# A recommendation tower on one core: table 0's load behind the row numbers, the turn of tile 2 ahead of gram 3, the last cast in two parts

### What is the reference?

```python
e = jnp.stack([tbl_0[ids[:, 0]], ..., tbl_25[ids[:, 25]]], axis=1)
all_emb = jnp.concatenate([bottom_output[:, None, :], e], axis=1)      # 512 x 27 x 128
gram = jnp.einsum('bfd,bgd->bfg', all_emb, all_emb)
z = gram[:, _TRIU_I, _TRIU_J].reshape(512, -1)                         # 351 pairs
h = jnp.concatenate([z, r_bottom_output], axis=1)
h = jnp.maximum(h @ W_top1 + b_top1, 0.0)                              # 479 -> 512
h = jnp.maximum(h @ W_top2 + b_top2, 0.0)                              # 512 -> 256
y = h @ W_top3
```

### What does the change do?

ScalarE issues the load of table 0 behind its computation of `minus_row` instead of ahead of it. In the list of work, for the last tile alone, the turn and bias of tile 2 stand ahead of the first half of gram 3 and layer 2 of tile 2 stands ahead of the second half. The cast of the last half of `z_hi` is made in two parts, of 3 and 4 chunks, and layer 1 waits for the second part only at its fourth chunk.

```diff
+Z_FIRST = 3
...
     for t in range(1, TILES):
-        items += [gram[t][0], turn[t - 1], bias[t - 1], bottom[t], gram[t][1], layer2[t - 1]]
+        if t == LAST:
+            items += [turn[t - 1], bias[t - 1], gram[t][0], bottom[t], layer2[t - 1], gram[t][1]]
+        else:
+            items += [gram[t][0], turn[t - 1], bias[t - 1], bottom[t], gram[t][1], layer2[t - 1]]
...
-            load_table(act, 0)
             act.wait_ge(row_number_ready, 1)
             nc.scalar.mul(minus_row[:], row_number[:], -1.0).then_inc(minus_row_ready, 1)
+            load_table(act, 0)
             act.wait_ge(minus_row_ready, 1)
...
-                    nc.scalar.copy(round_of(z_hi[:, t % 2], r), z[:, :, :, r]).then_inc(z_hi_ready, 1)
+                    if (t, r) == (LAST, ROUNDS - 1):
+                        nc.scalar.copy(round_of(z_hi[:, t % 2], r)[:, 0:Z_FIRST], z[:, 0:Z_FIRST, :, r]).then_inc(z_hi_first_ready, 1)
+                        nc.scalar.copy(round_of(z_hi[:, t % 2], r)[:, Z_FIRST:Z_CHUNKS],
+                                       z[:, Z_FIRST:Z_CHUNKS, :, r]).then_inc(z_hi_ready, 1)
+                    else:
+                        nc.scalar.copy(round_of(z_hi[:, t % 2], r), z[:, :, :, r]).then_inc(z_hi_ready, 1)
...
-                    pe.wait_ge(z_hi_ready, ROUNDS * (t + 1))
+                    if t == LAST:
+                        pe.wait_ge(z_hi_ready, ROUNDS * t + 1)
+                        pe.wait_ge(z_hi_first_ready, 1)
+                    else:
+                        pe.wait_ge(z_hi_ready, ROUNDS * (t + 1))
                     for g in range(Z_CHUNKS):
+                        if t == LAST and g == Z_FIRST:
+                            pe.wait_ge(z_hi_ready, ROUNDS * (t + 1))
```

More of the change, by code:

```diff
@@ L259, in build @@
         z_hi_ready = sem("z_hi_ready")
+        z_hi_first_ready = sem("z_hi_first_ready")
         z_lo_ready = sem("z_lo_ready")
```

### What did one profiled run look like?

One profiled execution on the slowest core, in us unless ns is written; L12 is line 12 of the kernel. 1 busy time (PEld: TensorE's weight loads), 2 busy tenths in 40 slices (PEclk: granted clock), 3 DMA queues, 4 the chain that ended last, 5 costly groups with the idle time before them and its releaser, 6 DMA issues.

```text
span 116.7 us, 3696 instructions
## 1 busy us (share of the span) xinstructions
PE 101.2 (87%) x1533; PEld 81.7 (70%) x1533; DVE 83.8 (72%) x220; ACT 79.1 (68%) x155; POOL 70.7 (61%) x78
## 2 busy tenths in 40 slices
PE   5999999699898979969749999989997796896992
PEld 5999876466585747656648977867766685695981
DVE  2089999999999999876599595970659504768141
ACT  3199799999999999996693776840568303792130
POOL 2367777776777678777777777777777760000000
PEclk9999999999999999999999999999999999999999
DMA  2999999999999651992211222122222110000000
GB/s 37 287 273 300 266 251 238 218 245 242 220 295 376 239 140 45 263 313 59 63 46 45 60 55 53 45 51 66 55 51 66 46 45 22 6 6 8 0 0 1
DMA packets 6766, 14.87 MB, mean 127 GB/s; under 512 B 1943, under 2 KB 2584, under 8 KB 6749
## 3 DMA queue, kind: packets, MB, share of 16 engines
q1 hardware_dynamic: 4354, 9.53, 31.0%
q0 software_dynamic: 2240, 4.59, 15.5%
q10 hardware_dynamic: 154, 0.51, 1.3%
HBM read 14.62 MB, written 0.00 MB: 125 GB/s over the span
## 4 chain that ended last, share of the span: by engine, by line
PE 39%; ACT 31%; issue 11%; DVE 10%; POOL 4%; DMA 2%; DVEq 0%; POOLq 0%; ACTq 0%
ACT feat L412 9%; DVE z L440 9%; PE gram_ps L679 7%; ACT distance L563 6%; ACT table_hi L555 5%; PE h_ps L749 4%; PE h_ps L708 4%; ACT one_hot L566 4%; PE h_ps L747 4%; PE h_ps L709 3%; PE h_ps L712 3%; POOL rows_sb L383 3%; ACT z_hi L599 2%; ACT w_hi L571 2%; DMA rows_sb<-tbl,ids_sb 2%
## 5 line engine op out<-in xcount | busy, mean ns | idle before, releaser
L383 POOL DMA_INDIRECT rows_sb<-tbl,ids_sb x70 | 69.9, 998 | 24.5 <-issue 20.1
L477 DVE TENSOR_SCALAR_CACHE_REDUCE one_hot<-ids_spread_sb,row_number 125x512 fp32r<-125x512 int32 (+1 forms) x50 | 33.4, 729 | 4.4 <-DMA ids_spread_sb<-ids_by_table 4.4
L660 PE MATMUL fill_ps<-one_hot,table_hi 125*128 125x512 f32 (+1 forms) x72 | 21.1, 409 | 3.4 <-DVE one_hot L477 3.4
L440 DVE COPY z<-gram_ps 27x112 f32<-27x112 f32 x64 | 16.8, 262 | 5.8 <-PE gram_ps L679 5.0
L440 ACT COPY z<-gram_ps 27x112 f32<-27x112 f32 x64 | 15.4, 241 | 7.4 <-PE gram_ps L679 6.7
L412 ACT COPY feat<-fill_ps 128x512 f32<-128x512 f32 (+2 forms) x24 | 18.9, 841 | 2.2 <-PE fill_ps L642 1.4
L660 PEld LDWEIGHTS fill_ps<-one_hot,table_hi 125*128 125x128 f32 x72 | 12.0, 188 | 9.3 <-DVE one_hot L477 7.8
L664 PE MATMUL fill_ps<-one_hot,table_lo 125*128 125x512 f32 (+1 forms) x72 | 17.1, 379 | 0.0
L679 PEld LDWEIGHTS gram_ps<-feat 128*27 128x27 f32 x1024 | 10.8, 104 | 6.9 <-issue 5.4
L679 PE MATMUL gram_ps<-feat 128*27 128x27 f32 x1024 | 13.0, 193 | 2.6 <-ACT feat L412 1.6
L664 PEld LDWEIGHTS fill_ps<-one_hot,table_lo 125*128 125x128 f32 x72 | 13.0, 188 | 2.8 <-DVE table_lo L487 0.2
(11 more groups left out here) (65 smaller groups left out, 126.9 us busy)
## 6 DMA issues: line engine op xcount, KB each, us to landing
raw_sb<-tbl SPq DMA_DIRECT2D x7, 448.0 KB
ids_spread_sb<-ids_by_table SPq DMA_DIRECT2D x9, 256.0 KB, 8.5
rows_sb<-tbl,ids_sb POOLq DMA_INDIRECT x70, 5.6
raw_sb<-w SPq DMA_DIRECT2D x2, 512.0 KB, 5.4
h<-w SPq DMA_DIRECT2D x1, 512.0 KB, 7.5
w_sb<-w SPq DMA_DIRECT2D x1, 512.0 KB
raw_sb<-tbl ACTq DMA_DIRECT2D x1, 448.0 KB
h<-tbl SPq DMA_DIRECT2D x1, 448.0 KB
```

The source lines that it names most:

```text
L383: pool.indirect_dma_start(rows_sb[:, t % 2, i, :], None, tables[f], bass.IndirectOffsetOnAxis(ap=ids_sb[:, t, f:f + 1], axis=0),).then_inc ...
L440: last = copy_on(engine)(dst, src.rearrange("f s g -> f g s"))
L477: nc.vector.tensor_scalar(chunk, ids_looked_up(n), this_row, 0.0, ALU.is_equal, ALU.add, accum_out=hits[0:SPREAD, n, c:c + 1]).then_inc(on ...
L660: nc.tensor.matmul(into, table_hi[0:SPREAD, m % 2, c], one_hot_chunk(m, c), start=(c == 0), stop=False)
```

### How long did it take before?

| what | value |
|---|---|
| median of three runs | 118.68 us (118.26 to 119.13) |
| the profiled execution: its own time, its span | 118.58 us, 116.7 us |
| TensorE, VectorE, ScalarE busy | 87%, 72%, 68% of the span |
| GpSimd: 70 gathers, mean of one, idle ahead of them | 998 ns, 24.5 us in all |
| last gather issued, its rows landed, last gram begun | 94.81, 97.29, 98.25 us |
| ScalarE's first cast of table 0 | starts at 5.89 us, after 2.53 us of waiting for its DMA |
| ScalarE's wait for the first filled bank | 0.76 us, until 14.64 us |
| ScalarE's last cast to `z_hi` (128x448) | 0.56 us, from 105.89 us; first product of layer 1 at 106.51 us |

### Did it help?

Slower: a run takes 3.3% more time than it did.

| | before | changed |
|---|---|---|
| median | 119.13 us (118.26 to 121.39, 5 runs) | 124.78 us (122.01 to 126.28, 5 runs) |
| ratio, 95% interval | | 1.033 (1.018 to 1.048) |
| span of the profiled execution | 116.7 us | 123.0 us |
| mean granted clock in it | 0.998 | 0.958 |

The kernel became slower, by 1.8 to 4.8%. The kernel before was timed again beside the experiments: 118.82 us (13 runs) beside the first four, 119.88 us (7 runs) beside the last two.

What follows compares the result with a forecast made beforehand. The prediction took the start of GpSimd's train of gathers and the stretch behind the last gather to set the time. Its terms, -0.7 + 0.35 - 0.25 = -0.6 us, gave 118.1 us, range 117.0 to 119.1.

Steps and rivals of the forecast that it cites:

- The slack: ScalarE's 0.76 us wait for the first filled bank and TensorE's 1.47 us wait for gathered rows, absorbing table 0's delay.
- term one: At the start: with table 0 out of their way, row numbers land 0.7 us earlier, so gathers start earlier: -0.7 us.
- Term two: At the end: turn, bias and layer 2 ahead of gram 3's halves; second half's copies start 0.35 us later: +0.35.
- Term three: Last layer 1 starts after 3 of 7 chunks of a 0.56 us cast: -0.25 us.
- The rival: Row numbers no earlier, table 0 too late, gram 3's halves each +0.5 us: about 119.9 us; slower by over 1%: 0.11.

Runs made afterwards that it cites:

- the first four: Kernel before with only table 0's load moved, or only new end and cast; changed kernel with table 1 held, or 36 warm-up transposes: 123.41, 120.58, 123.62, 126.16 us.
- the last two: Changed kernel with broadcast loads sent behind table 0's load, 121.18 us; or with them held until table 0 landed, 121.86 us.

### Why was the prediction wrong?

The forecast was 118.1 us, 0.6 us faster; the kernel took 124.78 us against 119.13 us. The main cause of the loss is the load of table 0. Moved behind the row numbers, it is issued 1.14 us later (1.87 us instead of 0.73 us) but served 5.9 us later: ScalarE's first cast starts at 11.77 us instead of 5.89 us. Alone, this move takes the kernel from 118.82 to 123.41 us (ratio 1.043, 1.034 to 1.051); the other two parts of the change, alone, show no difference by the ratio (1.004, 0.996 to 1.011, resting on three of ten executions), though the median of all ten is 120.58 us; what is left open there stands below, at TensorE's clock.

**The step that failed: "issued some 1.5 us later, the first cast starts up to 1.5 us later".** That sentence of the prediction took the delay of the issue for the delay of the landing; the cast started 5.9 us later. Before, table 0 was issued in the same moment as the small load of row numbers and ahead of SyncE's two broadcast loads (`ids_spread`, issued from 1.18 to 2.07 us). Issued at 1.87 us it stands behind them, and not a packet of it moved before 5 us, with the DMA engines only 53% busy from 3 to 4 us (83% with the load moved alone). Three runs bear this out. With table 1 and all behind it held back until table 0 had landed, the cast started at 9.81 us, so about 2 us of the 5.9 are owed to table 1 and later loads. With the broadcast loads and all behind them sent behind table 0 (which itself was issued no earlier), it started at 6.97 us. With table 0 alone on the way behind the row numbers, at 5.89 us, as before the change. What makes a later transfer wait for the broadcast ones, while the engines have time, is not shown.

For what happens once both queues have packets there is a rule. The Trainium skill, "DMA: Bandwidth & Descriptors", section "Queues, rings and completion order", has each engine take turns between the queues that have work, a packet at a time. The trace agrees from 7 to 8 us of the changed kernel (56.2% of the engines' time for SyncE's queue, 48.2% for ScalarE's, 38 and 40 packets). From 3 to 5 us ScalarE's queue moved none; whether it had work in the engines by then isn't shown, so the rule doesn't account for that wait.

**The slack: right in kind, too small for what came.** The prediction set 0.76 us of ScalarE's waiting and 1.47 us of TensorE's wait for gathered rows against a small delay. Of 5.9 us, gram 0 still showed 4.9 us. With the load moved alone, h1 of tile 2 was 3.8 us late, and the end 3.5 us. So about 1 us was taken up between the first cast and gram 0, and 1.1 us in TensorE's former wait.

**The gain of term one: mechanism right, size too small, and worthless.** The row numbers landed earlier, as forecast; GpSimd's first gather started 2.0 us earlier (2.88 us instead of 4.87 us) where 0.7 us was estimated. But the forecast -0.7 us needed TensorE to be late by no more than about 0.8 us where it had waited 1.47 us for rows. It came later, and the head start of the gathers only made the rows wait for it.

**Term two, the new order at the end: -0.2 us instead of +0.35 us.** The sum let turn, bias and layer 2 of tile 2 delay gram 3, whose second half would end near 104.0 us, and its copies start 0.35 us later. With the end changed alone, these copies started 6.13 us behind h1 of tile 2 (before 6.35 us). As forecast, layer 2 now stood ahead of the second half. But gram 3's halves took only 1.27 and 1.49 us, where the second had taken 1.76 us before, with a stop of 0.30 us in the issue of its products. The new order isn't what took this stop away: with the load moved alone and the old order kept, the second half took 1.47 us and its copies started 6.09 us behind h1. Against that, the new order neither costs nor gains anything that one execution can show.

**Term three, the cast in two parts: -0.12 us instead of -0.25 us.** The first part, 3 of 7 chunks, took 0.35 us against 0.56 us for the whole, so it ended 0.21 us earlier, and layer 1 started 0.12 us earlier.

Together the end gains 0.34 us up to the last layer 1 against the kernel before, and 0.07 us against the load moved alone, less than the runs resolve. But TensorE now sits idle for 1.93 us ahead of that layer instead of 1.16 us, and in the profiled executions of the changed kernel and of the end alone its granted clock fell to 0.50 (1.2 GHz) within about 1 us of the start of that layer 1, which then took 6.75 us instead of 5.30 us in the changed kernel. The same fall shows in all six profiled executions with the new end, behind 1.92 to 1.94 us of idle time, and in neither of the two with the old end, behind 1.16 us. (With the longer warm-up the clock fell already before that layer began.) One such fall costs more than the end gains; whether it also lies behind the higher median of the end alone isn't shown. The Trainium skill, "TensorE: Matmul & The Clock Gate", section "Part 1: The HAM clock gate", states that this clock knows two levels only, half and full. These traces agree (0.50 and 1.00, with mixed values only where a stretch spans a change). Whether the longer idle time is what brings the fall was not tried and stays open: ahead of the first layer 1 TensorE was idle for 2.05 us in the kernel before too, and kept its full clock there.

**The rival was nearer, in one of its three conditions.** It had the row numbers land no earlier, the late table 0 hold ScalarE and TensorE back beyond the slack, and each half of gram 3 lose 0.5 us: 119.9 us. The second is what happened; the row numbers did land earlier, and gram 3's halves lost nothing. Of its price 1.0 us was for gram 3, so the late table was given next to nothing, where it cost 4.6 us alone. The direction was foreseen there, the size was not.

The clock was not the cause of the loss at the start. With the load moved alone it was at half for most of 12 to 16 us (mean 0.57), around a stretch of 2.66 us without work. In the changed kernel with a longer warm-up it stayed full there, and gram 0 came only 0.33 us earlier, no more than table 0 happened to land earlier (cast at 11.41 us instead of 11.77 us).

### What carries over to other kernels?

When loads go out from several engines in the first microseconds, the order in which they are issued across all of them can matter far more than the time of issue: falling behind two broadcast loads, with a table's load on their heels, turned 1.1 us into 5.9 us. Before a load is moved, list what all queues issue between its old and its new place, and price the move from the landing of what would then be ahead of it. A head start for one stream (here the gathers, 2.0 us) pays only if the streams that meet it, with what the move costs them, still arrive in time.

### What was not expected of the hardware?

- Behind two broadcast loads of 256 KB a later load of another queue moved no packet for some 3 us, with the DMA engines 53% busy from 3 to 4 us of the changed kernel (83% with the load moved alone) and 59% from 4 to 5 us with table 1 held back.
- The load of row numbers (52 KB) landed 1.9 us behind its issue with table 0's load out of its way, 3.9 us with it.
- With twelve more warm-up transposes the changed kernel took 126.16 us against 124.78 us (ratios to the kernel before 1.046 to 1.067 and 1.018 to 1.048, which overlap, so that it was made slower still isn't shown), with a stop of 2.04 us in TensorE's stream near its end that nothing in the profile explains.
- TensorE's clock was at half in the last layer 1 of all six profiled executions in which it had been idle for 1.92 to 1.94 us ahead of it, and at full in both with 1.16 us.
- Casting 3 of 7 chunks took 0.35 us, 4 of 7 took 0.40 us, all 7 together 0.56 us.
